# Linear attention: the bounded exponential of the keys as two ScalarE activations in place of one activation and a VectorE minimum

## The diff under test

For the keys, ScalarE makes r = max(-k, 0) from PSUM into `ek`, signals it with `m_done`, waits for that semaphore, and makes exp(-r) in place, which equals exp(min(k, 0)). VectorE no longer takes the minimum; it goes from `e_done` straight to `fk`. The feature map of the queries (`query_features`) keeps its minimum on VectorE.

```diff
             def key_exp(p, j):
                 p, j = p + j // JP, j % JP
                 act.wait_ge(k_done, p * JP + j + 1)
-                nc.scalar.activation(ek[:, j % 2], k_view(j), ACT.Exp).then_inc(e_done, 1)
+                J = p * JP + j
+                nc.scalar.activation(ek[:, j % 2], k_view(j), ACT.Relu, scale=-1.0).then_inc(m_done, 1)
+                act.wait_ge(m_done, J + 1)
+                nc.scalar.activation(ek[:, j % 2], ek[:, j % 2], ACT.Exp, scale=-1.0).then_inc(e_done, 1)
...
                 dve.wait_ge(e_done, J + 1)
-                nc.vector.tensor_scalar(ek[:, j % 2], ek[:, j % 2], 1.0, None, ALU.min).then_inc(m_done, 1)
-                dve.wait_ge(m_done, J + 1)
                 nc.vector.scalar_tensor_tensor(fk[:, j % 2], k_view(j), 0.0, ek[:, j % 2], ALU.max, ALU.add)\
                     .then_inc(f_done, 1)
```

## What the kernel has to compute

```python
def _feature_map(x):
    return jnp.where(x > 0, x + 1.0, jnp.exp(x))

# L0 cross attention: kv has 32 x 1500 rows of 256, 16 heads of 16
k, v = jnp.split(kv @ Wkv.T, 2, axis=-1)
q, k = _feature_map(q), _feature_map(k)          # by heads
kv_summary = jnp.einsum('bhsd,bhse->bhde', k, v)
k_sum = k.sum(axis=-2)
z = 1.0 / (jnp.einsum('bhld,bhd->bhl', q, k_sum)[..., None] + EPS)
attn = jnp.einsum('bhld,bhde->bhle', q, kv_summary) * z
out = attn * gate @ Wo.T
```

## Where the time went without the edit

| measure | value |
|---|---|
| median of three runs | 1626.22 us (1625.19 to 1627.24) |
| profiled execution, its own time | 1625.58 us |
| its span | 1623.8 us |
| mean granted TensorE clock | 0.965 |
| PE busy over the whole span | 1483.5 us (91%) |
| DVE busy | 1262.0 us (78%) |
| ACT busy | 924.0 us (57%) |
| POOL busy | 563.7 us (35%) |

### Its profile

The page is one execution under the profiler, slowest core; times in us unless marked ns, Lnnn a source line. Parts: engine busy times, 40 slices in busy tenths (PEclk is TensorE's granted clock), DMA queues, the critical chain, the costliest instruction groups (busy, mean ns, idle before and its releaser), DMA issues. The chain is left out here.

```text
span 1623.8 us, 35806 instructions
## 1 busy us (share of the span) xinstructions
PE 1483.5 (91%) x11911; PEld 1323.1 (81%) x11911; DVE 1262.0 (78%) x2910; ACT 924.0 (57%) x1961; POOL 563.7 (35%) x862
## 2 busy tenths in 40 slices
PE   3999999999999999999844999999996899999995
PEld 2999999999999999999733999999994555555562
DVE  3787777878777878777687999999973677777775
ACT  2666566656666666666443777777763444444441
POOL 1333333333333333333253444444433333333321
PEclk9999999999999999999955999999998999999997
DMA  9212212212212222222025576776764666667630
GB/s 206 77 40 76 75 38 76 76 42 71 76 43 71 76 57 56 76 63 51 1 64 197 187 241 206 230 220 218 231 173 113 146 162 161 158 179 179 165 97 9
DMA packets 79863, 190.18 MB, mean 117 GB/s; under 512 B 7347, under 2 KB 55819, under 8 KB 75819
## 3 DMA queue, kind: packets, MB, share of 16 engines
q1 hardware_dynamic: 70555, 174.43, 38.5%
q0 software_dynamic: 3552, 9.70, 3.0%
q10 hardware_dynamic: 5712, 5.51, 1.0%
HBM read 180.18 MB, written 9.44 MB: 117 GB/s over the span
## 5 line engine op out<-in xcount | busy, mean ns | idle before, releaser
L283 POOL TENSOR_TENSOR ctx_lo<-ctx_first,ctx_hi 125x512 fp32r<-125x512 f32 x192 | 241.2, 1257 | 549.6 <-ACT ctx_hi L443 549.6
L50 PE MATMUL ps_g<-ctx_hi,fk_hi 125*128 125x258 f32 x768 | 219.4, 286 | 18.7 <-DVE fk_lo L531 18.7
L50 PE MATMUL ps_k<-wk_hi,cT_hi 128*125 128x256 f32 x768 | 232.4, 303 | 0.6 <-DVE cT_lo L516 0.6
L52 PE MATMUL ps_g<-ctx_hi,fk_lo 125*128 125x258 f32 x768 | 217.3, 283 | 0.0
L51 PE MATMUL ps_k<-wk_lo,cT_hi 128*125 128x256 f32 x768 | 216.9, 282 | 0.0
L51 PE MATMUL ps_g<-ctx_lo,fk_hi 125*128 125x258 f32 x768 | 216.9, 282 | 0.0
L52 PE MATMUL ps_k<-wk_hi,cT_lo 128*125 128x256 f32 x768 | 216.0, 281 | 0.0
L516 DVE TENSOR_TENSOR cT_lo<-ps_t,cT_hi 128x500 fp32r<-128x500 f32 x192 | 129.4, 674 | 100.1 <-ACT cT_hi L430 100.1
L451 ACT ACTIVATE fk_hi<-fk 125x512 fp32r<-125x512 f32 x192 | 121.6, 633 | 122.2 <-DVE fk L525 122.1
L1031 POOL CAST wo_hi<-wo 128x256 fp32r<-128x256 f32 x231 | 109.9, 480 | 174.4 <-PE ps_h L52 174.3
L430 ACT ACTIVATE cT_hi<-ps_t 128x500 fp32r<-128x500 f32 x192 | 112.9, 588 | 91.6 <-PE ps_t L303 89.7
(11 more groups left out here) (305 smaller groups left out, 4201.6 us busy)
## 6 DMA issues: line engine op xcount, KB each, us to landing
ctx_first<-in_ctx SPq DMA_DIRECT2D x32, 1344.0 KB
wi<-in_L_ffn_Wi SPq DMA_DIRECT2D x21, 1408.0 KB, 7.6
wo<-in_L_ffn_Wo SPq DMA_DIRECT2D x21, 1408.0 KB, 9.2
ctx_second<-in_ctx SPq DMA_DIRECT2D x24, 896.0 KB
c_ctx<-in_ctx SPq DMA_DIRECT2D x24, 896.0 KB
rows_out<-ex_y ACTq DMA_DIRECT2D x21, 256.0 KB, 7.6
ctx_first<-in_ctx SPq DMA_DIRECT2D x32, 156.0 KB
c_mask<-in_mask_BxS_bk SPq DMA_DIRECT2D x32, 93.8 KB, 6.6
```

What stands on the lines that cost most here:

```text
L50: nc.tensor.matmul(out, lhs[0], rhs[0], start=start, stop=False)
L52: return nc.tensor.matmul(out, lhs[1], rhs[0], start=False, stop=stop)
L283: nc.gpsimd.tensor_tensor(mem["ctx_lo"][:, j % 3, :, 0:D], rows(j), mem["ctx_hi"][:, j % 3, :, 0:D], ALU.subtract).then_inc(clo_done, 1)
```

## Forecast, written ahead of the run

The prediction took TensorE to bound the changed stage; removing 15 waits for `fk_lo` of about 1.15 us, 17 us of 1626 us, gave 1610 us, between 1604 and 1625 us, with chance 0.78 of faster.

## Timing with the edit

The kernel now needs 1.2% less time.

The changed kernel takes 1606.24 us (median of four runs, 1604.84 to 1607.04), the kernel before 1626.72 us beside it (1625.19 to 1627.24). The ratio is 0.9875, with a 95% interval of 0.9858 to 0.9892: 20.5 us less, faster. The profiled execution took 1604.84 us, its span is 1603.1 us and the mean granted clock 0.966, against 0.965 before.

What follows compares the result with a forecast made beforehand.

Steps and rivals of the forecast that it cites:

- TensorE sets the pace, and its repeated wait for `fk_lo` is the only thing to be won.: Changed stage: TensorE busy 46.83 of 48 us; its only repeating wait is for `fk_lo`, 15 times, 17.6 us in all.
- The long minimum ahead of the stall is what the change takes off the path.: On VectorE before the late `fk_lo`: one minimum takes 1.42 us instead of 0.42, and everything behind it comes later by that.
- 15 stalls of about 1.15 us, 17 us.: TensorE's waits for `fk_lo`, once a pair of batches: nearly all go, 17 us of 1626 us, with no gain elsewhere.
- The minimum's removal alone brings `fk_lo` up to 1.4 us earlier, which ends nearly all of the stall.: At the stall: `fk_lo` comes up to 1.4 us earlier, against a TensorE wait of at most 1.2 us.
- The second activation is harmless, since ScalarE has time to spare.: On ScalarE: about 0.59 us more a step, rising from 29.3 to about 36.4 us in 48 us, still below TensorE.
- The strongest way to a slower kernel: ScalarE's second activation delays `cT_hi` and `ctx_hi`, holding TensorE at two places a pair: 19 us added, 1645 us; slower 0.12.

## Review

### Why the prediction was right, and where it was off

The prediction was 1610 us, with 1604 to 1625 us as its range and faster as the likeliest outcome; measured were 1606.24 us against 1626.72 us, a ratio of 0.9875 (0.9858 to 0.9892).

The main cause of the gain: before, TensorE stood still once in each pair of batches for one `fk_lo` of VectorE (the low part of the key features), and lost 1.39 us there (48.19 us from pair to pair before, 46.80 us after). That `fk_lo` was late because two VectorE operations ahead of it had started while GpSimd's `ctx_lo` subtraction ran: the minimum took 1.42 us instead of 0.42, and the gating product (`ag` times `gate`) 1.29 us instead of 0.43. The change ends both collisions. It takes the minimum away; and its second activation on ScalarE moves `ctx_hi`, ScalarE's copy that `ctx_lo` waits for, and with it `ctx_lo`, later by about 0.67 us against VectorE's chain (`ctx_lo` starts 3.36 us after the `fk_lo` one step earlier with one activation and no minimum, 4.03 us with two), so that the gating product starts first and stays short.

Point by point:

- *TensorE sets the pace, and its repeated wait for `fk_lo` is the only thing to be won.* Right. The 15 waits of 17.6 us became one of 1.1 us, and TensorE shows no other wait between 100 and 700 us.
- *The long minimum ahead of the stall is what the change takes off the path.* Right, but only part of the cause, and taking it away was not needed. With the minimum put back behind the two activations, where it and the product both stay short, the kernel took 1611.4 us. With the minimum kept in the kernel before and only its collision removed, by cutting one `ctx_lo` subtraction a pair to 4 columns, the kernel took 1611.7 us. With the minimum and its collision kept and the gating product's collision removed in the same way, it took 1610.3 us. Either one ends most of the stall: of the 1.39 us a pair, 0.42 us is left with the minimum freed and 0.53 us with the product freed.
- *15 stalls of about 1.15 us, 17 us.* The mechanism held and the size was too small. The row of the wait (1.17 us) counts from the modelled end of the matmul before. From start to start the stall cost 1.45 + 0.22 us where two matmul steps take 0.24 us: 1.43 us. Fifteen times the 1.39 us from pair to pair gives 20.9 us, against 20.5 us measured.
- *The minimum's removal alone brings `fk_lo` up to 1.4 us earlier, which ends nearly all of the stall.* Too much. With the minimum left out and no second activation the gating product met `ctx_lo` and took 1.43 us, so that from `fk_lo` to `fk_lo` it was 4.77 us against 5.84 us before, 1.07 us less; 0.30 us a pair of the stall stayed: 1610.1 us. The whole change brought `fk_lo` 2.08 us earlier.
- *The second activation is harmless, since ScalarE has time to spare.* Right in the sign, and the reasoning missed that it helps. It put 9 us of work on ScalarE in 48 us, where 7.1 us had been forecast, and made VectorE wait 101 times, 62.9 us in all, and no wait of TensorE came of it. By the pair it was worth 0.30 us (47.10 us without it, 46.80 us with it), 4.5 us in fifteen pairs, for the delay of `ctx_lo`; the medians of the two kernels, 1610.1 and 1606.2 us, point the same way, but their runs overlap (1606.74 to 1612.54 us and 1604.84 to 1607.04 us).
- *The strongest way to a slower kernel: the second activation delays ScalarE's other work and holds TensorE, 1645 us.* It did not come about. Only with the minimum on VectorE as well did such a hold appear: a weight load of TensorE waited 0.23 us a pair for ScalarE's copy of the sums, in a kernel of 1611.4 us.

The prediction read the 1.42 us of the minimum and took it as the length of an operation. It was a collision; asked that way, the same trace showed a second one on the same path, and that ScalarE sets when `ctx_lo` starts.

The Trainium skill's page "SBUF — State Buffer", section "Who interferes with whom", says that VectorE and GpSimd share a pair of SBUF ports and, of VectorE operations in a mode that uses two ports, that "Whoever issues first gets the shared pair for the whole instruction; the other fully blocks (not throttle)". It counts `tensor_scalar`, the form of the minimum, among those that can run in such a mode; no run here shows the mode. The times agree in both directions: the minimum and the product, started during `ctx_lo`, ended 0.27 to 0.29 us after it, and a `ctx_lo` that started during an `fk_lo` took 1.47 to 1.63 us instead of 1.19 and ended 1.04 to 1.06 us after the `fk_lo`. The section also counts `tensor_tensor` with both inputs in SBUF among the operations that contend with a GpSimd operation that reads SBUF; the gating product is one, and took 1.29 us against 0.43.

### What to carry to other kernels

Where one operation in a trace has two durations far apart (0.42 and 1.42 us here), look at what the other engines ran at its start before counting the long one as work: shortening one GpSimd operation a pair, with every VectorE operation kept, gave 15 of the 20 us. Not every collision costs: before, 44 of the 192 minimums were long, three in nearly every pair, and TensorE waited once in a pair; with only the gating product's collision removed all 44 stayed long and the kernel took 1610.3 us. A pipeline that repeats itself also repeats its collisions (the gating product took 1.29 or 1.30 us in fifteen of the 16 pairs before), so a change on an engine with time to spare can act by moving another engine's start, here by 0.67 us; compare starts against a common event, not only durations. And price a stall of TensorE by starts of matmuls, as the shown wait was 1.17 us of a loss of 1.43.

### What the runs showed of the hardware that was not expected

- Adding work to one engine and taking none from another made the kernel faster: with the minimum still on VectorE and a second activation on ScalarE it took 1611.4 us, against 1626.7 us before.
- Which of two operations starts first decides which one is long: with one activation and no minimum, `ctx_lo` started 0.04 us ahead of the gating product, and the product took 1.43 us; with the minimum put back behind the two activations, `ctx_lo` started 0.20 us behind the minimum, which stayed at 0.41 us, and took 1.27 us itself.
- Two functions alternating on ScalarE, 192 times each, came with one table load of 1.28 us, as the one function of before did.
